# Attention's high halves made by ScalarE instead of VectorE, with smaller mask and column products

## The chip, the cores and the metric

The kernel is one program on all eight cores of one Trainium2 chip. Each core works on a whole image (two cores per image) and leaves its half of the channels; the cores don't exchange anything. The metric is the device time of the slowest core in microseconds, as a median over runs.

## The reference

The whole network has four layers on an input of (4, 128, 64, 64): a Mamba block, a convolution with made filters, attention followed by experts, and a two-way SSD followed by experts. The change is in the attention of the third layer. Its input `q` is a layer norm of the 4096 tokens with 128 channels each, and it is query, key and value at once:

```
sim = einsum('blh,bmh->blm', q, q) / sqrt(128)
sim = where(eye(L), -1e9, sim)          # a token does not attend to itself
attn = softmax(sim, axis=-1)
out = einsum('blm,bmh->blh', attn, q)
```

## The kernel before

Attention runs between a layer norm that leaves `q` as two f16 halves (`q_high`, `q_low`, and turned `v_high`, `v_low`, each f32 value being the sum of its halves) and the experts' own norm. Queries come in 8 blocks of 512, keys in 32 chunks of 128. Because keys and queries are the same, the matrix of exponentials is symmetric, so only the part with the key at or after the query block is computed: 144 steps `(i, m)`, query block `i` and key chunk `m`, row after row of blocks. Of each row the first four steps lie in the diagonal block; the others, 112 in all, are called far.

A step goes through four engines:

- TensorE, `scores`: three f16 products of 128x512 (L1729 to L1731) give the scores of 128 keys and 512 queries. In a step of the diagonal block a fourth product (L1735) adds -30000 on the diagonal; its moving operand is a 512 wide window of `strip`, a 128x896 tile with one slanted line of ones.
- ScalarE: one exponential (L1803) into `weight`, with the sum of the row in `row_sum`. At every eighth step up to the eighty-first it also issues two loads of the experts' weights.
- VectorE, `split_weight`: a cast to f16 gives the high half in `split` (L1817), a subtraction of f32 and f16 gives the low half (L1819). The cast may overwrite a slot of `split` (5 slots) only when the products of five steps before have read it and, for a far step, when its transpose has left.
- TensorE, `values`: three products with `v_high` and `v_low` (L1746, L1748 need the high half, L1751 the low half) into `out_ps`.

For a far step a DMA on SP's queue transposes both halves into `mirrored` (L1715). Four transposed steps make up an item group; each item is three products (`mirror`, L1764 to L1766), one item per step, from four steps behind the group's last step on. VectorE adds each finished group into `raw` (L1829, L1826). A row's last item comes seven steps into the next row, and the next group's first item only twelve steps into it, so four far steps in each row have no item. The row sums of the transposed part are the column sums of the far weights: GpSimd adds them up two steps at a time in `below_sum` (L1884 the first pair of a row, L1887 the others, 128x1024). When a row has ended, `column` (L1777) turns them into one value per query by products of one column with a constant vector, four chunks of 128 queries, both halves of the pair summed in PSUM; VectorE takes the result (L1844).

TensorE's order is written out: at iteration `g` the scores of step `g + 3`, the values of step `g`, the mirror item that is due, and the column of a row four steps after its end. ScalarE, VectorE and GpSimd each follow the steps in order. `weight` has 4 slots, and so have the scores' banks.

Of the kernel before, what the change touches and what calls it, by code (L numbers as in the profile page):

```python
# [11 lines left out]
F16 = mybir.dt.float16  # L12
# [1642 lines left out]
def build_attention(nc, const, q_high, q_low, v_high, v_low, masks, weights, raw, share):  # L1655
# [4 lines left out]
    DIAG = TILE - CH  # L1660
# [8 lines left out]
    def last(i):  # L1669
        return steps.index((i, KEYS - 1))  # L1670
# [7 lines left out]
    def sums_to(g):  # L1678
        return far.index(g) // 2 + 1
# [7 lines left out]
    with Part(nc, "at") as part:  # L1687
# [10 lines left out]
        (scores_done, exp_done, w_split, w_done, values_done, mirror_done, mirror_added, evicted, cleared, below_added,  # L1698
         column_done, column_taken, total_done, share_done) = part.sems(
            "scores_done exp_done w_split w_done values_done mirror_done mirror_added evicted cleared below_added "  # L1700
# [3 lines left out]
        with nc.Block() as block:  # L1704
# [16 lines left out]
            def _(pe):  # L1721
                def scores(g):

                    i, m = steps[g]
                    if g >= SCORES:
                        pe.wait_ge(exp_done, g - SCORES + 1)
                    keys, queries = chunk(m, CH), chunk(i)
                    at_diagonal = m // BLOCKS == i
                    nc.tensor.matmul(score_ps[g % SCORES][:], q_high[:, keys], q_low[:, queries], start=True, stop=False)  # L1729
                    nc.tensor.matmul(score_ps[g % SCORES][:], q_low[:, keys], q_high[:, queries], start=False, stop=False)  # L1730
                    last_one = nc.tensor.matmul(score_ps[g % SCORES][:], q_high[:, keys], q_high[:, queries],  # L1731
                                                start=False, stop=not at_diagonal)
                    if at_diagonal:

                        last_one = nc.tensor.matmul(score_ps[g % SCORES][:], never[:],  # L1735
                                                    strip[:, bass.ds(DIAG - m % BLOCKS * CH, TILE)], start=False, stop=True)
                    last_one.then_inc(scores_done, 1)
# [33 lines left out]
                def column(i):  # L1771

                    pe.wait_ge(below_added, sums_to(last(i)))
                    pe.wait_ge(evicted, i + 1)
                    for k in range(BLOCKS):
                        for h in range(2):
                            last_one = nc.tensor.matmul(out_ps[i % 2][:, k:k + 1], below_sum[:, h, chunk(k, CH)],  # L1777
                                                        const.mean[:, 0:1], start=(h == 0), stop=(h == 1))
                    last_one.then_inc(column_done, 1)
# [15 lines left out]
            def _(act):  # L1795
                act.wait_ge(cleared, 1)
                for g, (i, m) in enumerate(steps):
                    act.wait_ge(scores_done, g + 1)
                    if g >= SLOTS:
                        act.wait_ge(w_done, g - SLOTS + 1)  # L1800
                        if is_far(g - SLOTS):
# [3 lines left out]
                                         ).then_inc(exp_done, 1)  # L1805
                    if g % 8 == 0 and g // 8 < weights.EARLY:
                        weights.load(act, g // 8)

            @block.vector
            def _(dve):  # L1810
                def split_weight(g):
                    dve.wait_ge(exp_done, g + 1)
                    if g >= SPLITS:
                        dve.wait_ge(values_done, g - SPLITS + 1)
                        if is_far(g - SPLITS):
                            dve.wait_ge(turned[g % SPLITS], turns(g - SPLITS))
                    nc.vector.tensor_copy(split[:, g % SPLITS, 0, :], weight[:, g % SLOTS, :]).then_inc(w_split, 1)  # L1817
# [56 lines left out]
            def _(pool):  # L1874
                nc.gpsimd.memset(row_sum[:], 0.0).then_inc(cleared, 1)
                for f in range(0, len(far), 2):
# [8 lines left out]
                    else:  # L1885
                        pool.wait_ge(below_added, f // 2)
                        nc.gpsimd.tensor_tensor(below_sum[:], below_sum[:], terms, ALU.add).then_inc(below_added, 1)  # L1887


class Masks:  # L1890

    DIAG = TILE - CH
    NEVER, BELOW = -30000.0, -0.25

    def __init__(self, part):
        self.strip = part.sb("strip", [CH, self.DIAG + TILE], F16)
# [4 lines left out]
    def fill(self, nc, pool):  # L1901
# [5 lines left out]
                                base=-self.DIAG, pattern=[[1, self.strip.shape[1]]], channel_multiplier=-1  # L1907
# [1225 lines left out]
```

## Time and profile before

| | us |
|---|---|
| median of the runs | 2028.0 |
| the runs | 2019.2 to 2028.91 |
| the profiled execution | 2012.29 |
| its span on core 0, the slowest | 2010.5 |
| spans of the eight cores | 1999.1 to 2010.5 |
| TensorE busy over the span | 1751.4 (87%) |
| VectorE busy | 1567.6 (78%) |
| GpSimd busy | 1294.7 (64%) |
| ScalarE busy | 1149.4 (57%) |

The profile is one execution on its slowest core; times in it are from the span's start. The attention's steps lie from 1029 to 1347 us. A row of the grouped view gives an instruction's line, engine, operation, what it writes and reads, its shape and count, then busy us and the mean ns of one, and the idle time ahead of it with what ended it. PE is TensorE, PEld its weight loads, DVE is VectorE, ACT is ScalarE, POOL is GpSimd. A product's own time overlaps the next one's, so the spacing of starts is what it costs.

### The profile page before, as it was taken

How to read it: one execution, taken by the hardware profiler on the slowest of the kernel's cores; microseconds unless marked ns; L12 is line 12 of the kernel's file. 1: busy time of each engine (PE TensorE's matmuls, PEld its weight loads, DVE VectorE, ACT ScalarE, POOL GpSimd, SP SyncE). 2: the span in 40 equal slices, each digit the busy share in tenths (PEclk: the TensorE clock that was granted, in tenths of full speed). 3: DMA queues.
4: the chain of work that ended last, by engine and by line, in shares of the span. 5: the costliest groups of instructions: out<-in, count | busy, mean ns of one | idle time of the engine just before them, and what ended most of it. 6: DMA issues, size and time to landing. Idle time of an engine off the chain costs nothing. (4 is left out here: it accounts for less than half of the span.)

```text
span 2010.5 us, 23054 instructions; the slowest of 8 cores (1999.1 to 2010.5 us)
## 1 busy us (share of the span) xinstructions
PE 1751.4 (87%) x6782; PEld 805.6 (40%) x6782; DVE 1567.6 (78%) x1970; ACT 1149.4 (57%) x2146; POOL 1294.7 (64%) x872
## 2 busy tenths in 40 slices
PE   8888889898989898887889999988987889888778
PEld 3333333333333333333333344433554555555344
DVE  4899999999999999985789989876015777777341
ACT  4667767676777776642253333324027989999510
POOL 1699999999999999975944544322101666666310
PEclk9899999999999999998889999998997989999889
DMA  3444444444444444410048876432743224232064
GB/s 83 146 163 164 157 164 168 169 166 150 161 156 169 169 169 169 169 63 1 0 88 168 172 154 106 82 53 83 237 140 101 84 85 137 85 108 82 0 224 134
DMA packets 206091, 255.25 MB, mean 127 GB/s; under 512 B 134950, under 2 KB 161294, under 8 KB 187534
## 3 DMA queue, kind: packets, MB, share of 16 engines
q1 hardware_dynamic: 198458, 242.22, 39.7%
q10 hardware_dynamic: 7508, 11.56, 1.8%
q8 instruction: 55, 0.90, 0.2%
q14 instruction: 70, 0.57, 0.1%
HBM read 222.15 MB, written 2.23 MB: 112 GB/s over the span
## 5 line engine op out<-in xcount | busy, mean ns | idle before, releaser
L1172 DVE TENSOR_TENSOR_SCAN m_state<-m_fade_ps,m_carried,m_driven 128x512 f32<-128x512 f32 x512 | 620.2, 1261 | 12.1 <-ACT m_fade_ps L1077 11.5
L1254 POOL TENSOR_TENSOR m_seen<-m_state,m_c_wide 128x1024 f32<-128x1024 f32 x254 | 595.7, 2378 | 15.2 <-DVE m_state L1172 14.1
L951 PE MATMUL m_y_ps<-m_seen,k_ident 128*128 128x512 f32 x1024 | 487.5, 603 | 37.1 <-POOL m_seen L1254 37.1
L1077 ACT ACTIVATE m_fade_ps<-m_dt,m_decay 128x512 f32<-128x512 f32 x512 | 349.1, 689 | 225.7 <-DVE m_state L1172 224.7
L951 PEld LDWEIGHTS m_y_ps<-m_seen,k_ident 128*128 128x128 f32 x1024 | 186.7, 190 | 314.7 <-issue 207.7
L1160 DVE TENSOR_TENSOR m_driven<-m_dtu_ps,m_b_wide 128x1024 f32<-128x1024 f32 x192 | 229.5, 1196 | 0.9 <-DVE m_carried L1186 0.9
L1803 ACT ACTIVATE at_weight<-at_score_ps,aq_below 128x512 f32<-128x512 f32 x144 | 99.0, 687 | 204.7 <-PE at_score_ps L1731 150.6
L1220 POOL TENSOR_TENSOR m_driven<-m_dtu,m_b_wide 128x1024 f32<-128x1024 f32 x64 | 152.0, 2375 | 34.3 <-POOLq L274 34.3
L1887 POOL TENSOR_TENSOR at_below_sum<-at_below_sum,at_weight 128x1024 f32<-128x1024 f32 x49 | 121.7, 2484 | 73.3 <-ACT at_weight L1803 72.3
L1819 DVE TENSOR_TENSOR at_split<-at_weight,at_split 128x512 f16<-128x512 f32 x144 | 139.4, 968 | 4.9
L909 PE MATMUL m_pre_ps<-l_normed,m_wconv_t 128*128 128x512 f32 x240 | 123.6, 611 | 21.8 <-ACT m_u L1013 21.8
L1817 DVE CAST at_split<-at_weight 128x512 f16<-128x512 f32 x144 | 126.3, 877 | 11.7 <-ACT at_weight L1803 11.5
L2914 POOL TENSOR_TENSOR s_xdd<-s_xdt,b_scalars 128x256 f32<-128x256 f32 x64 | 54.5, 852 | 72.9 <-DVE s_xdt L2801 72.9
L2923 POOL TENSOR_TENSOR s_c_fade<-s_c_fade,s_c_t 128x256 f32<-128x256 f32 x64 | 47.7, 745 | 53.0 <-ACT s_c_fade L2707 53.0
L909 PEld LDWEIGHTS m_pre_ps<-l_normed,m_wconv_t 128*128 128x128 f32 x240 | 45.1, 193 | 84.3 <-issue 50.8
L2822 DVE SCALAR_TENSOR_TENSOR s_state<-s_state,b_scalars,s_state_ps 128x128 f32<-128x128 f32 x124 | 37.3, 341 | 51.3 <-PE s_y_ps L2585 51.3
L1884 POOL COPY at_below_sum<-at_weight 128x1024 f32<-128x1024 f32 x7 | 9.1, 1302 | 102.0 <-PE at_out_ps L1777 93.3
L1746 PE MATMUL at_out_ps<-at_split,aq_v_high 128*128 128x512 f16 x144 | 56.1, 389 | 14.9 <-DVE at_split L1817 14.9
L900 PE MATMUL m_pre_ps<-l_normed,m_wgate_t 128*128 128x512 f32 x60 | 35.2, 671 | 36.1 <-ACT m_gate L1038 25.3
L1751 PE MATMUL at_out_ps<-at_split,aq_v_high 128*128 128x512 f16 x144 | 55.9, 388 | 9.3 <-DVE at_split L1819 7.5
L2992 POOL MEMSET s_mix<- 1x128 f32 x1 | 0.2, 195 | 94.5 <-POOLq L274 94.5
L1729 PE MATMUL at_score_ps<-aq_q_low,aq_q_high 128*128 128x512 f16 x144 | 56.5, 393 | 2.8 <-PEq L274 2.8
(511 smaller groups left out, 3467.0 us busy)
## 6 DMA issues: line engine op xcount, KB each, us to landing
m_b_wide<-rows_dram SPq DMA_DIRECT2D x64, 1024.0 KB, 7.5
m_c_wide<-rows_dram SPq DMA_DIRECT2D x64, 1024.0 KB, 5.8
f_ring<-in_L_ffn_weight SPq DMA_DIRECT2D x70, 512.0 KB, 9.6
f_ring<-in_L_ffn_weight ACTq DMA_DIRECT2D x22, 512.0 KB, 4.8
s_wide<-sf_rows SPq DMA_DIRECT2D x8, 1024.0 KB, 5.1
s_wide<-sb_rows SPq DMA_DIRECT2D x8, 1024.0 KB, 5.1
f_ring<-in_L_ffn_weight SPq DMA_DIRECT2D x32, 256.0 KB, 6.2
s_pairs<-sf_rows SPq DMA_DIRECT2D x16, 256.0 KB, 6.2
```

The source lines that it names most:

```text
L909: last = nc.tensor.matmul(pre_ps[:], wconv_t[v][:, h, k, :], normed[:, bass.ds(t * TILE + k, TILE)], start=(k == 0), stop=(ends and t > 0))
L951: nc.tensor.matmul(y_ps[h][:], const.ident[:], seen[:, n % AHEAD, h, :], start=False, stop=(n == NS - 1)).then_inc(y_done, 1)
L1077: nc.scalar.activation(ring_bank(q, n, h)[:], dt[q % 2][:, h, :], ACT.Exp, scale=decay[:, h, n:n + 1]).then_inc(fade_done, 1)
L1160: nc.vector.tensor_tensor(driven[:, s % DRIVES, :, :], dtu_ps[:], b_wide[g % 2][:, s % ROWS, :].unsqueeze(1).to_broadcast([CH, HALVES, TILE]),
L1172: nc.vector.tensor_tensor_scan(state[:, n % AHEAD, h, :], ring_bank(q, n, h)[:], driven[:, s % DRIVES, h, :], carried[q % 2][:, h, n:n + 1 ...
L1220: nc.gpsimd.tensor_tensor(driven[:, s % DRIVES, :, :], dtu[q % 2][:], b_wide[g % 2][:, s % ROWS, :].unsqueeze(1).to_broadcast([CH, HALVES, ...
L1254: nc.gpsimd.tensor_tensor(seen[:, n % AHEAD, :, :], state[:, n % AHEAD, :, :], c_wide[g % 2][:, s % ROWS, :].unsqueeze(1).to_broadcast([CH ...
L1729: nc.tensor.matmul(score_ps[g % SCORES][:], q_high[:, keys], q_low[:, queries], start=True, stop=False)
L1803: nc.scalar.activation(weight[:, g % SLOTS, :], score_ps[g % SCORES][:], ACT.Exp, bias=below[:, 0:1], scale=1.0 / math.sqrt(CH), accum_out ...
L1817: nc.vector.tensor_copy(split[:, g % SPLITS, 0, :], weight[:, g % SLOTS, :]).then_inc(w_split, 1)
L1819: nc.vector.tensor_tensor(split[:, g % SPLITS, 1, :], weight[:, g % SLOTS, :], split[:, g % SPLITS, 0, :], ALU.subtract).then_inc(w_done, 1)
L1887: nc.gpsimd.tensor_tensor(below_sum[:], below_sum[:], terms, ALU.add).then_inc(below_added, 1)
```

## The change

ScalarE makes the high half by a copy right after its exponential, with the waits that VectorE's cast had; VectorE keeps the subtraction. The mask product covers only the 128 columns that hold the diagonal, and `strip` is 128x128. GpSimd joins the two halves of `below_sum` after the last pair of a row, and `column` makes one product per chunk of 128 queries in place of two.

```diff
--- before.py
+++ after.py
@@ -1657,7 +1657,6 @@
 
     KEYS = TOK // CH
     BLOCKS = TILE // CH
-    DIAG = TILE - CH
     steps = [(i, m) for i in range(TPB) for m in range(BLOCKS * i, KEYS)]
     far = [g for g, (i, m) in enumerate(steps) if m // BLOCKS > i]
     pairs = [(i, j) for i in range(TPB) for j in range(i + 1, TPB)]
@@ -1695,9 +1694,9 @@
         out_ps = [part.ps(f"out_ps{k}", [CH, TILE]) for k in range(2)]
         mirror_ps = [part.ps(f"mirror_ps{k}", [CH, TILE]) for k in range(2)]
         strip, never, below = masks.strip, masks.never, masks.below
-        (scores_done, exp_done, w_split, w_done, values_done, mirror_done, mirror_added, evicted, cleared, below_added,
+        (scores_done, exp_done, w_split, w_done, values_done, mirror_done, mirror_added, evicted, cleared, below_added, below_joined,
          column_done, column_taken, total_done, share_done) = part.sems(
-            "scores_done exp_done w_split w_done values_done mirror_done mirror_added evicted cleared below_added "
+            "scores_done exp_done w_split w_done values_done mirror_done mirror_added evicted cleared below_added below_joined "
             "column_done column_taken total_done share_done")
         turned = [part.sem(f"turned{k}") for k in range(SPLITS)]
 
@@ -1732,8 +1731,8 @@
                                                 start=False, stop=not at_diagonal)
                     if at_diagonal:
 
-                        last_one = nc.tensor.matmul(score_ps[g % SCORES][:], never[:],
-                                                    strip[:, bass.ds(DIAG - m % BLOCKS * CH, TILE)], start=False, stop=True)
+                        last_one = nc.tensor.matmul(score_ps[g % SCORES][:, chunk(m % BLOCKS, CH)], never[:], strip[:],
+                                                    start=False, stop=True)
                     last_one.then_inc(scores_done, 1)
 
                 def values(g):
@@ -1770,12 +1769,11 @@
 
                 def column(i):
 
-                    pe.wait_ge(below_added, sums_to(last(i)))
+                    pe.wait_ge(below_joined, i + 1)
                     pe.wait_ge(evicted, i + 1)
                     for k in range(BLOCKS):
-                        for h in range(2):
-                            last_one = nc.tensor.matmul(out_ps[i % 2][:, k:k + 1], below_sum[:, h, chunk(k, CH)],
-                                                        const.mean[:, 0:1], start=(h == 0), stop=(h == 1))
+                        last_one = nc.tensor.matmul(out_ps[i % 2][:, k:k + 1], below_sum[:, 0, chunk(k, CH)],
+                                                    const.mean[:, 0:1], start=True, stop=True)
                     last_one.then_inc(column_done, 1)
 
                 for g in range(AHEAD):
@@ -1803,18 +1801,18 @@
                     nc.scalar.activation(weight[:, g % SLOTS, :], score_ps[g % SCORES][:], ACT.Exp,
                                          bias=below[:, 0:1], scale=1.0 / math.sqrt(CH), accum_out=row_sum[:, i, m:m + 1]
                                          ).then_inc(exp_done, 1)
+                    if g >= SPLITS:
+                        act.wait_ge(values_done, g - SPLITS + 1)
+                        if is_far(g - SPLITS):
+                            act.wait_ge(turned[g % SPLITS], turns(g - SPLITS))
+                    act.wait_ge(exp_done, g + 1)
+                    nc.scalar.activation(split[:, g % SPLITS, 0, :], weight[:, g % SLOTS, :], ACT.Copy).then_inc(w_split, 1)
                     if g % 8 == 0 and g // 8 < weights.EARLY:
                         weights.load(act, g // 8)
 
             @block.vector
             def _(dve):
                 def split_weight(g):
-                    dve.wait_ge(exp_done, g + 1)
-                    if g >= SPLITS:
-                        dve.wait_ge(values_done, g - SPLITS + 1)
-                        if is_far(g - SPLITS):
-                            dve.wait_ge(turned[g % SPLITS], turns(g - SPLITS))
-                    nc.vector.tensor_copy(split[:, g % SPLITS, 0, :], weight[:, g % SLOTS, :]).then_inc(w_split, 1)
                     dve.wait_ge(w_split, g + 1)
                     nc.vector.tensor_tensor(split[:, g % SPLITS, 1, :], weight[:, g % SLOTS, :],
                                             split[:, g % SPLITS, 0, :], ALU.subtract).then_inc(w_done, 1)
@@ -1885,15 +1883,18 @@
                     else:
                         pool.wait_ge(below_added, f // 2)
                         nc.gpsimd.tensor_tensor(below_sum[:], below_sum[:], terms, ALU.add).then_inc(below_added, 1)
+                    if m == KEYS - 2:
+                        pool.wait_ge(below_added, f // 2 + 1)
+                        nc.gpsimd.tensor_tensor(below_sum[:, 0, :], below_sum[:, 0, :], below_sum[:, 1, :], ALU.add
+                                                ).then_inc(below_joined, 1)
 
 
 class Masks:
 
-    DIAG = TILE - CH
     NEVER, BELOW = -30000.0, -0.25
 
     def __init__(self, part):
-        self.strip = part.sb("strip", [CH, self.DIAG + TILE], F16)
+        self.strip = part.sb("strip", [CH, CH], F16)
         self.never = part.sb("never", [CH, CH], F16)
         self.below = part.sb("below", [CH, 1])
         self.made = part.sem("masks_made")
@@ -1904,7 +1905,7 @@
         nc.gpsimd.memset(self.below[:], self.BELOW).then_inc(self.made, 1)
         pool.wait_ge(self.made, 3)
         nc.gpsimd.affine_select(out=self.strip[:], in_=self.strip[:], compare_op=ALU.not_equal, fill=1.0,
-                                base=-self.DIAG, pattern=[[1, self.strip.shape[1]]], channel_multiplier=-1
+                                base=0, pattern=[[1, CH]], channel_multiplier=-1
                                 ).then_inc(self.made, 1)
         nc.gpsimd.affine_select(out=self.never[:], in_=self.never[:], compare_op=ALU.not_equal, fill=self.NEVER,
                                 base=0, pattern=[[-1, CH]], channel_multiplier=1).then_inc(self.made, 1)
```

## Rows read from the trace of the kernel before

**Rows 1.** Stretches, core 0: busy us (instructions) by engine, granted clock, DMA share, GB/s.

```profile
1028.00:1346.00 318.00, 292.54 (x1340) 131.30 (x1341) 278.65 (x331) 112.13 (x288) 131.80 (x58) 0.97 0.67 130
1028.00:1034.00 6.00, 4.71 (x14) 1.80 (x15) 2.13 (x5) 1.59 (x5) 0.99 (x2) 0.57 0.31 80
1118.00:1121.00 3.00, 1.08 (x6) 0.23 (x4) 2.96 (x3) 0.78 (x2) 2.31 (x1) 1.00 0.47 87
1122.00:1125.00 3.00, 3.00 (x8) 1.06 (x7) 2.93 (x5) 0.78 (x2) 1.32 (x1) 0.50 0.87 161
```

**Rows 2.** Order of time, TensorE, the stage's beginning and end: start us, us.

```profile
1029.29 0.59 PE L1729 MATMUL at_score_ps<-aq_q_low,aq_q_high 128*128 128x512 f16 x1 [2.79 <-PEq L274]
...
1343.26 1.84 PE L1777 MATMUL at_out_ps<-k_mean,at_below_sum 128*128 128x1 f32 x16
1344.96 0.38 PE L1764 MATMUL at_mirror_ps<-at_mirrored,aq_v_high 128*128 128x512 f16 x1
...
1346.68 0.38 PE L1766 MATMUL at_mirror_ps<-at_mirrored,aq_v_high 128*128 128x512 f16 x1
```

**Rows 3.** Waits, 1025 to 1360 us: us in total, times, longest us.

```profile
POOL at_below_sum L1884 <- PE at_out_ps L1777: 93.3, 6, 16.6
...
PEld at_out_ps L1751 <- DVE at_split L1819: 23.8, 31, 2.6
PEld at_out_ps L1746 <- DVE at_split L1817: 23.7, 21, 2.4
```

**Rows 4.** Order of time, 1111 to 1122 us, all engines: start us, us.

```profile
1111.94 0.92 ACTq L2038 DMA_DIRECT2D f_ring<-in_L_ffn_weight  x2
...
1114.86 2.78 DVE L1819 TENSOR_TENSOR at_split<-at_weight,at_split 128x512 f16<-128x512 f32 x1
...
1117.97 2.34 POOL L1887 TENSOR_TENSOR at_below_sum<-at_below_sum,at_weight 128x1024 f32<-128x1024 f32 x1 [0.89 <-ACT at_weight L1803]
...
1118.16 2.44 DVE L1817 CAST at_split<-at_weight 128x512 f16<-128x512 f32 x1
1118.35 0.38 PE L1731 MATMUL at_score_ps<-aq_q_high 128*128 128x512 f16 x1
1118.77 0.69 ACT L1803 ACTIVATE at_weight<-at_score_ps,aq_below 128x512 f32<-128x512 f32 x1 [0.87 <-PE at_score_ps L1731]
1119.35 0.19 ACT L1803 ACTIVATION_READ_ACCUMULATOR at_weight<-at_score_ps,aq_below 128x1 f32 x1
...
1120.65 0.10 PEld L1746 LDWEIGHTS at_out_ps<-at_split,aq_v_high 128*128 128x128 f16 x1 [2.41 <-DVE at_split L1817]
...
1121.24 0.42 DVE L1817 CAST at_split<-at_weight 128x512 f16<-128x512 f32 x1
...
1121.69 0.69 DVE L1819 TENSOR_TENSOR at_split<-at_weight,at_split 128x512 f16<-128x512 f32 x1
```

**Rows 5.** Grouped instructions by shape, 999 to 1347 us.

```profile
L1819 DVE TENSOR_TENSOR at_split<-at_weight,at_split 128x512 f16<-128x512 f32 x144 | 139.4, 968 | 4.9
L1817 DVE CAST at_split<-at_weight 128x512 f16<-128x512 f32 x144 | 126.3, 877 | 11.7 <-ACT at_weight L1803 11.5
...
L1384 POOL TENSOR_TENSOR lr_even<-lr_even,fr_raw 128x512 f32<-128x512 f32 x2 | 2.5, 1268 | 0.0
...
L1948 ACT ACTIVATE aq_q_high<-ar_q_in 128x512 f16<-128x512 f32 x4 | 2.5, 628 | 1.3 <-DVE ar_q_in L408 1.3
```

**Rows 6.** The transposed tile, 1110 to 1150 us, its last row.

```profile
DMA to landing us min/median/max: 3.1/3.8/10.5
```

**Rows 7.** Order of time, GpSimd, behind the filling of the masks.

```profile
1013.64 1.16 POOL L1954 TENSOR_TENSOR aq_q_low<-ar_q_in,aq_q_high 128x512 f16<-128x512 f32 x1 [7.35 <-ACT aq_q_high L1948]
```

**Rows 8.** Grouped instructions of ScalarE, 100 to 900 us.

```profile
L1077 ACT ACTIVATE m_fade_ps<-m_dt,m_decay 128x512 f32<-128x512 f32 x489 | 334.0, 689 | 223.3 <-DVE m_state L1172 222.7
L1089 ACT ACTIVATE m_carried<-m_state 128x4 f32<-128x4 f32 x123 | 24.2, 197 | 0.0
...
L1043 ACT ACT_TABLE_LOAD x14 | 18.0, 1283 | 0.3
```

## The prediction, made before the changed kernel was run

> **What bounds the kernel now.** I first looked for the stage. The grouped instructions put every changed line between 1029 and 1347 us, in attention; the chain that ended last lies wholly in the last experts' products and says nothing of it, so the stage must be read by itself.
>
> The stretches [rows 1] show what a stage with two nearly full engines looks like: over 318 us TensorE is busy 292.5 and VectorE 278.7. Which of them sets the pace? TensorE's own pace is seen at the stage's end, where from 1344.96 to 1346.68 it starts a product every 0.215 us, nine of them [rows 2]. Its account of the stage, from the first product at 1029.29 to the last at 1346.68, 317.6 us with its issue:
> - wide products: 144 steps x 6, 112 mirror items x 3 and 32 masks, 1232 in all, x 0.215 = 264.9
> - seven columns, each 16 one-column products in 1344.96 - 1343.26 = 1.70 us [rows 2]: 11.9
> - a mean granted clock of 0.97 over 318 us [rows 1]: 3% of it, 9.5
> - the rest, 31.3, is waiting.
>
> The waits [rows 3] agree with the last term: TensorE's weight loads wait 23.8 us for the low half and 23.7 us for the high half, both made by VectorE, 52 times in all. Each such wait is longer than the slip of the products by about 0.33 us (the wait of 2.41 us before 1120.65 [rows 4] is a slip of 1120.65 - 1118.35 - 0.22 = 2.08), so 47.5 - 52 x 0.33 = 30.3 us. No wait of any size is put down to ScalarE or a DMA.
>
> Why is VectorE late? The groups [rows 5] give the cast 877 ns mean and the subtraction 968, but undisturbed ones take 0.42 and 0.69 us and start 0.45 apart [rows 4], 1.14 for both. The difference is GpSimd: its addition starts at 1117.97 and takes 2.34 us; the cast that starts at 1118.16 takes 2.44 and ends just after it. At 1114.86 a subtraction, with 2.78 us, does the same. So whichever VectorE instruction of these two kinds meets an addition stands until its end. In the stage that is (0.877 - 0.42 + 0.968 - 0.69) x 144 = 106 us of VectorE over 56 GpSimd operations, 1.9 each. Two steps with their casts and subtractions (2.3) and one addition (2.3) cost VectorE up to 4.6 us; two steps cost TensorE 18 x 0.215 = 3.9 with mirror items, 2.6 without. This is the bound: VectorE behind GpSimd, worst in the four steps of each row that have no mirror item (1118 to 1121 is one such place: TensorE busy 1.08 of 3 us [rows 1]).
>
> **The cast moved to ScalarE.** It removes 144 casts from VectorE: 144 x 0.877 = 126 us busy, of which 66 were standing. It adds to ScalarE 144 copies; the nearest row is its own f32 to f16 copy of the same size, 628 ns (L1948) [rows 5]. An exponential occupies ScalarE for 0.58 + 0.19 = 0.77 us (1118.77 and 1119.35) [rows 4], so a step costs it 0.77 + 0.63 = 1.4 us, and 0.9 more in the eleven steps that issue expert weights [rows 4]. TensorE's step is 1.94 with an item, 1.29 without; ScalarE is below it except in four steps of a row, where it loses 0.5 us, less than its lead. The copy isn't on the critical path as long as this lead lasts. The lead: scores run three steps ahead. Without items the high half is wanted about 3 x 1.29 = 3.9 us after its scores, the low half 0.43 later, 4.3. Exponential, copy and subtraction take 0.77 + 0.63 + 0.69 = 2.1. Slack is 2.2 us, with items 4.
>
> What queues behind the copy: it waits for the products and the transpose of five steps before, and the next exponential and the weight issues stand behind it on ScalarE; TensorE's scores wait for those exponentials four steps on. In the trace that transpose is never what VectorE waited for; in the window where it lands latest the median is 3.8 us, the longest 10.5 [rows 6].
>
> **What is left of the stall.** The subtractions still meet GpSimd. In a row's four steps without items VectorE has 2 x (2.34 + 2 x 0.69) + 0.69 for a mirror's addition = 8.1 us, TensorE 5.2; of the deficit of 2.9 the slack takes 2.2. I take 1 us for each of six rows, and 1 for the start: 7 of 30 stay, 23 go. Bounds: all 30 go; or half, 15, if the subtractions inherit the collisions the casts had. I take a value near the first because VectorE's 4.6 us for two steps fall to 3.7, below TensorE's 3.9.
>
> This collision is what the Trainium skill (SBUF — State Buffer, "Who interferes with whom") describes: the casts take the port pair shared with GpSimd, and a subtraction with two inputs in SBUF also contends with any GpSimd instruction that reads SBUF. By that page the change frees only one of the two kinds; the subtraction of 2.78 us agrees. What it would mean here is the first of the other cases below.
>
> **Columns.** Eight products instead of sixteen: 7 x 0.85 = 6.0 us off TensorE. They stand in TensorE's stream back to back, so all of it counts (at worst 5, if the first load shows). The added joining of halves costs GpSimd an addition of 128x512, 1.27 us (L1384) [rows 5], 7 times, where it is idle (it waits 93.3 us for columns [rows 3]); it ends more than two steps before the column, four steps behind the row, asks for it. If that cover were gone it would cost up to 7 x 1.27 = 9.
>
> **Mask.** 32 products of 512 columns become 128. The trace has no such f16 product. The one-column products follow each other every 0.106 us [rows 2], with f32 weights that load longer than f16 ones, so the price lies between 0.1 and the 0.215 of now; nearer the first, since the width falls by four: 32 x 0.115 = 3.7 us off, at the least 0. The Trainium skill (TensorE: Matmul & The Clock Gate, "Back-to-back issue gap") has about 81 ns for a stream of load and product at 128 columns; by it this would be 4.3. Filling the smaller strip is shorter for GpSimd, which right behind it waits 7.35 us for ScalarE [rows 7]: worth nothing.
>
> **Clock.** The stage starts low (0.57 over 6 us, 2.6 us lost) and keeps that. The other 6.9 us are lost in short stretches at 1.2 GHz; at 1118 to 1121 the clock is 1.00 while TensorE stands, and at 1122 to 1125 it is 0.50 though TensorE is full [rows 1]. If standing causes the drop, fewer stalls give some of it back; I take half, 3.4 (0 to 6.9).
>
> **Sum.** 23 + 6.0 + 3.7 + 3.4 = 36 us off 317.6. Nothing after the stage depends on its absolute time: the weights it loads early are issued by step, and the next loads come after it. The profiled execution took 2012.3 us with a span of 2010.5; the runs' median, 2028.0, is 0.8% above it. Scaled, 2028.0 x (1 - 36/2012.3) = 1992 us. Faster or slower means here by over 0.5%, about 10 us, which is about what a measurement of this kernel can tell from no change.
>
> **The other cases.**
> - *The subtractions inherit the collisions.* For it: the addition starts as soon as the second exponential ends, and always before the subtraction of that step, which now comes 0.63 later. Against it: the slack, and that a pair now fits. Gain 15 + 6 + 3.7 + 0 = 25, time 2003. Chance 0.20.
> - *ScalarE's copy stands for transposes.* A fully collided subtraction ends 0.63 + 2.3 + 0.69 = 3.6 us after the copy starts, then the landing L; the copy five steps on can't start sooner than 3.6 + L. It beats TensorE's present pace, 317.6/144 = 2.2 us a step or 11 for five, only from L = 7.4. Single landings over 7.4 would cost about 1 us each: ten of them leave a gain of 25. Were L 8.5 throughout, 112/5 x 1.1 = 25 us would be lost in place of the gain: 2053, slower. Only the longest, 10.5, speaks for it, the median of 3.8 against. 0.10 for the mild form at 2003, 0.03 for the slow one.
> - *Copy and exponential don't share a table.* Each step would load twice, 144 x 2 x 1.283 = 370 us: 2400. Against it: from 100 to 900 us, 123 copies by L1089 stand among 489 exponentials, and the loads belong to lines of other functions (14 at L1043 and as many at each of three more) [rows 8]. 0.01.
> - *The gain is hidden.* VectorE wasn't what TensorE waited for, only mask and columns count: 9.7 us off, 2018. The waits speak against it. 0.04.
> - The forecast has 0.62.
>
> The forecast's bounds are 15 + 6 + 0 + 0 = 21 and 30 + 6 + 3.7 + 6.9 = 47 us off: 2007 to 1981. The median of before itself moved by 0.4% (2019.2 to 2028.9), so I widen to 1977 to 2012; it leaves out the last case, the slow one and some of the edges. Chances: faster 0.92 (forecast, first case, mild second), same 0.05, slower 0.03.
>
> **What would show it.** Right: the copy's group at about 0.63 us, x144, on ScalarE; the subtractions still up to 2.8; waits of TensorE for either half below 12 us; columns of 8 in about 0.85 us; masks spaced by 0.1; the stage 282 us from first to last product. Wrong: ScalarE's copies waiting for a DMA or for products, a subtraction mean above 1.3 us with TensorE's waits at 15 or more, table loads in the stage, or a mean clock below 0.97.

## The result, and the profile after

The changed kernel took 0.9739 of the time before, with an interval of 0.9701 to 0.9776: 2.6% faster, or 2028.0 x 0.9739 = 1975 us. The four executions behind it took 1970 to 1976 us; those before in the same comparison 2019 to 2029. (Executions in which a whole die ran at a lower clock are left out of the ratio.) The forecast was 1992, its range began at 1977. The direction was right, and so was what bounds the stage; the time was missed, by 17 us, and by 2 at the edge of the range.

The profiled executions stand closer: 2012.3 before, 1971.0 after, 41.3 us or 2.05%. Why the two comparisons differ is told with the experiments.

The gain lies in the stage. From the first to the last product of attention, by core: 317.4, 314.6, 317.0, 315.1, 317.2, 317.1, 315.2 and 317.0 us before; 273.9, 273.6, 272.1, 272.4, 273.9, 272.0, 278.4 and 273.2 after. The medians are 317.0 and 273.4, 43.6 apart. What comes behind the stage takes 658 to 666 us in both.

Windows of the changed kernel's core 0, with the columns of [rows 1]:

```profile
1028.00:1307.00 279.00, 270.19 (x1288) 125.20 (x1288) 200.98 (x192) 197.01 (x432) 144.04 (x65) 0.99 0.76 148
1028.00:1034.00 6.00, 3.86 (x11) 1.52 (x12) 2.26 (x4) 1.85 (x4) 1.49 (x2) 0.50 0.15 36
```

VectorE, busy 279 of 318 us in [rows 1], is now busy 201 of 279, and ScalarE 197. Neither is near full. TensorE is busy 270 of 279, and the granted clock is 0.99: the slow start is there (0.50, which is 1.2 GHz), the short falls to 0.50 later in the stage are gone. Before there were four on core 0, each some 3.4 us long:

```profile
1046.80:1050.20 3.40, 3.40 (x10) 1.21 (x8) 3.33 (x6) 0.78 (x2) 1.25 (x1) 0.50 0.99 188
1121.90:1125.30 3.40, 3.40 (x10) 1.23 (x9) 3.33 (x5) 0.78 (x2) 1.62 (x1) 0.50 0.83 153
1183.30:1186.70 3.40, 3.25 (x8) 1.15 (x9) 3.26 (x8) 0.47 (x1) 0.00 (x0) 0.51 1.12 317
1316.50:1319.90 3.40, 3.40 (x9) 1.21 (x8) 3.30 (x7) 0.78 (x2) 0.00 (x0) 0.50 0.82 150
```

The eight cores had 30 such falls in the stage before and have none after.

The changed kernel's waits, 1025 to 1320 us (us in total, times, longest), against [rows 3]:

```profile
POOL at_below_sum L1882 <- PE at_out_ps L1775: 65.4, 6, 11.6
DVE at_split L1817 <- ACT at_split L1809: 53.6, 53, 4.8
ACT at_split L1809 <- DMA at_mirrored<-at_split: 11.2, 7, 4.2
PEld at_out_ps L1750 <- DVE at_split L1817: 9.5, 14, 1.4
```

TensorE's waits for the two halves were 47.5 us in 52 waits; 9.5 in 14 are left for the low half, and 0.2 for the high one. VectorE now waits 53.6 us for ScalarE's copy, that is, it has time to spare. ScalarE's copies do wait for transposes, 7 times.

Its groups by shape, 1020 to 1310 us, against [rows 5]:

```profile
L1817 DVE TENSOR_TENSOR at_split<-at_weight,at_split 128x512 f16<-128x512 f32 x144 | 176.5, 1254 | 54.3 <-ACT at_split L1809 53.6
L1885 POOL TENSOR_TENSOR at_below_sum<-at_below_sum,at_weight 128x1024 f32<-128x1024 f32 x49 | 121.3, 2476 | 47.8 <-ACT at_weight L1801 46.7
...
L1809 ACT ACTIVATE at_split<-at_weight 128x512 f16<-128x512 f32 x144 | 90.7, 630 | 26.7 <-DMA at_mirrored<-at_split 11.2 <-ACT at_weight L1801 0.8 <-PE at_out_ps L1750 0.5
...
L1888 POOL TENSOR_TENSOR at_below_sum<-at_below_sum 128x512 f32<-128x512 f32 x7 | 10.8, 1550 | 0.5
```

Read the first line twice. The subtraction did not get cheaper by the change, it went from 968 ns to 1254. By the forecast's own price of 0.69 us undisturbed, the subtractions stood (0.968 - 0.69) x 144 = 40 us before and (1.254 - 0.69) x 144 = 81 after. They did inherit collisions with GpSimd; but no cast queues behind them any more.

One such place, in order of time (a row with x2 holds two instructions):

```profile
1042.50 2.35 POOL L1885 TENSOR_TENSOR at_below_sum<-at_below_sum,at_weight 128x1024 f32<-128x1024 f32 x1 [1.76 <-ACT at_weight L1801]
1042.52 0.63 ACT L1809 ACTIVATE at_split<-at_weight 128x512 f16<-128x512 f32 x1
...
1043.18 2.82 DVE L1817 TENSOR_TENSOR at_split<-at_weight,at_split 128x512 f16<-128x512 f32 x2 [0.70 <-ACT at_split L1809]
...
1045.46 0.39 PE L1750 MATMUL at_out_ps<-at_split,aq_v_high 128*128 128x512 f16 x1 [0.93 <-DVE at_split L1817]
```

Addition and copy start together; the copy runs at its full speed beside GpSimd. The row of VectorE holds two subtractions; by a price of 0.69 for the second, the first lasted from 1043.18 to 1045.31, past the end of the addition at 1044.85, and TensorE loses a microsecond. Five slips like this, of 0.75 to 1.1 us, lie between 1045 and 1058, all in the first row and three of them before its first mirror item at 1052.4; later there is one of 0.7.

This is core 0. On core 6, the slowest core of this execution with its stage of 278.4 us, TensorE also stood for a transpose:

```profile
1084.06 0.63 ACT L1809 ACTIVATE at_split<-at_weight 128x512 f16<-128x512 f32 x1 [5.22 <-DMA at_mirrored<-at_split]
...
1084.74 0.39 PE L1745 MATMUL at_out_ps<-at_split,aq_v_high 128*128 128x512 f16 x1 [1.61 <-ACT at_split L1809]
```

ScalarE's copy waited 5.22 us for the transpose of five steps before, more than the lead covers, and TensorE lost 1.61.

TensorE on core 0 in order of time: a mask and a column. The column's four products with f32 operands are recorded as eight, as the eight of before were as sixteen.

```profile
1088.38 0.22 PE L1734 MATMUL at_score_ps<-aq_strip,aq_never 128*128 128x128 f16 x1
1088.44 0.38 PE L1745 MATMUL at_out_ps<-at_split,aq_v_high 128*128 128x512 f16 x1
...
1101.56 0.95 PE L1775 MATMUL at_out_ps<-k_mean,at_below_sum 128*128 128x1 f32 x8
1102.37 0.38 PE L1728 MATMUL at_score_ps<-aq_q_low,aq_q_high 128*128 128x512 f16 x1
```

The mask takes 0.06 us of TensorE's order (0.05 or 0.06 in 30 of the 32, 0.11 in two), the column 0.81.

### The profile page after: what moved, and what is told of

It is laid out like the page before. It is cut to its first block and busy times, and to the rows that moved or that the text cites. A ratio compares the mean times of both kernels' runs of the same rounds, so it can differ in the third digit from the quotient of the medians.

```text
span 1969.2 us, 22950 instructions; the slowest of 8 cores (1960.4 to 1969.2 us)
## 1 busy us (share of the span) xinstructions
PE 1727.8 (88%) x6726; PEld 798.6 (41%) x6726; DVE 1483.8 (75%) x1826; ACT 1231.1 (63%) x2290; POOL 1306.3 (66%) x879
## 5 line engine op out<-in xcount | busy, mean ns | idle before, releaser
L1172 DVE TENSOR_TENSOR_SCAN m_state<-m_fade_ps,m_carried,m_driven 128x512 f32<-128x512 f32 x512 | 622.3, 1273 | 11.9 <-ACT m_fade_ps L1077 11.3
L951 PEld LDWEIGHTS m_y_ps<-m_seen,k_ident 128*128 128x128 f32 x1024 | 187.4, 190 | 313.3 <-issue 209.5
L1817 DVE TENSOR_TENSOR at_split<-at_weight,at_split 128x512 f16<-128x512 f32 x144 | 172.6, 1224 | 68.2 <-ACT at_split L1809 67.1
L1809 ACT ACTIVATE at_split<-at_weight 128x512 f16<-128x512 f32 x144 | 90.7, 630 | 47.2 <-DMA at_mirrored<-at_split 32.7
L2924 POOL TENSOR_TENSOR s_c_fade<-s_c_fade,s_c_t 128x256 f32<-128x256 f32 x64 | 47.5, 742 | 51.9 <-ACT s_c_fade L2708 51.9
```

Of the source, the lines that this page charges most:

```text
L951: nc.tensor.matmul(y_ps[h][:], const.ident[:], seen[:, n % AHEAD, h, :], start=False, stop=(n == NS - 1)).then_inc(y_done, 1)
L1172: nc.vector.tensor_tensor_scan(state[:, n % AHEAD, h, :], ring_bank(q, n, h)[:], driven[:, s % DRIVES, h, :], carried[q % 2][:, h, n:n + 1 ...
L1809: nc.scalar.activation(split[:, g % SPLITS, 0, :], weight[:, g % SLOTS, :], ACT.Copy).then_inc(w_split, 1)
L1817: nc.vector.tensor_tensor(split[:, g % SPLITS, 1, :], weight[:, g % SLOTS, :], split[:, g % SPLITS, 0, :], ALU.subtract).then_inc(w_done, 1)
```

## The experiments

Line numbers in the experiments' rows are those of their own kernels, a few lines off. A ratio is against runs of the kernel before on the same chip. Three chips were used, here A, B and C, and they differ: on A, TensorE's granted clock is 0.81 in short pieces all through the stage, in every kernel; on B and C there are cores whose stage holds no such piece, called undisturbed here, and these are what is compared there. In what follows a stand is a time in which TensorE waits, a fall is one of the short times at 1.2 GHz, and a stretch is a long time at 0.81. Dots in the edits stand for lines left out.

### The parts, one at a time

Two kernels, on chip A: the move of the cast alone, and the rest alone.

```diff
 # move alone: before, and
+    ...                                            # ScalarE: the waits that the cast had
+    act.wait_ge(exp_done, g + 1)
+    nc.scalar.activation(split[:, g % SPLITS, 0, :], weight[:, g % SLOTS, :], ACT.Copy).then_inc(w_split, 1)
-    ...                                            # VectorE: the same waits
-    nc.vector.tensor_copy(split[:, g % SPLITS, 0, :], weight[:, g % SLOTS, :]).then_inc(w_split, 1)
 # rest alone: the mask on 128 columns, the joined halves and the column of 8; the cast stays on VectorE
```

> The high half moves to ScalarE; mask of 512 columns and sixteen one-column products stay as before. Theory A (the stage's gain of 43.5 us is TensorE's waits for VectorE going from 31 to about 5.5 us, the low-clock loss from 9.5 to 2.6, columns 6.2 and masks 5.1): this alone takes 26 + 7 = 33 us off the stage, 317 to about 284 from first to last product, and the mean granted clock in the stage rises to 0.99. Theory B (the clock went up for another reason, such as fewer products): only 26 off, the clock stays at 0.97. Theory C (timed runs show 53 us, so 10 us come from outside the stage): the ratio lies 0.5% below what the stage's length gives.

Measured: ratio 0.992 (0.9906 to 0.9934); stage 303 to 311 us at a mean clock of 0.89 to 0.91, TensorE's waits for the halves 3.7 to 6.7 us.

> Narrow masks and joined columns, the cast stays on VectorE. Theory A: 11.3 us less work for TensorE, of which the part in stretches where VectorE sets the pace is lost again: 5 to 10 us off the stage, waits for VectorE longer than before, the clock still 0.97. Theory B: the clock rises to 0.99 here, and the stage loses 15 or more.

Measured: ratio 0.9993 (0.9967 to 1.0018); stage 313 to 324 at 0.87 to 0.92, waits 33 to 40.

The waits fall near nothing only with the move. But on this chip the clock takes a tenth of everything, so that the sizes say little; neither stage reached the length expected of it. The same two kernels on chip C:

> The kernel of e1 again, to find cores without a stretch at a granted clock of 0.81 in the stage. On such cores theory A gives 273 + 11.3 (the wider masks and the doubled columns back) = 284 us from first to last product, waits for both halves at 5 to 10 us, no stretch at 0.5 after the first 6 us. If the gain of the clock needed the narrow masks and columns as well, drops to 0.5 stay and it is 288 or more.

Measured: 1986.2 us at best, and in that execution no 0.81 on any core; stage 283.0 to 285.1, median 284.0, clock 0.99, no fall, waits 7.2 to 10.6 us. That is 33 off 317, where 33 were expected.

> The kernel of e2 again, for cores without a stretch at 0.81. Theory A: VectorE sets the pace, so of the 11.3 us of TensorE's work saved only a part shows: 306 to 312 us against 317, waits for VectorE as before or longer (47 us and more), three or four drops to 0.5. Had the parts simply added, it would be 305.7.

Measured: ratio 0.9955 (0.9919 to 0.9991); the cores without a piece at 0.81 need 309.4 to 313.3, median 309.5, at 0.96 to 0.97. That is 7.5 off 317, of the 5.1 + 6.2 = 11.3 that masks and columns save TensorE. The waits of its core 6:

```profile
PEld at_out_ps L1751 <- DVE at_split L1818: 28.8, 37, 2.6
PEld at_out_ps L1746 <- DVE at_split L1816: 18.8, 17, 2.4
```

That is 47.6 us here and 47.6 to 52.1 on the six cores, against 41.5 to 47.5 on the eight of the kernel before ([rows 3] has 47.5): a TensorE that asks sooner waits longer for the same VectorE. Falls follow too, four to six on a core, where three or four were expected. Core 1 has four and waits 52.1 us, core 6 has six and waits 47.6, and both stages are as long, 309.5 and 309.4: what TensorE loses to the clock it no longer waits. Only with the bound gone do the 11.3 count in full: 284 - 273 = 11.

### Is it GpSimd that holds VectorE?

The theory says that the cost of the casts was GpSimd's hold on VectorE. The rival says that two instructions a step were simply too many for VectorE, whoever runs beside it. So GpSimd's copies and additions are cut to one column of each half. These kernels leave out nearly all of the column sums.

```diff
+    nc.gpsimd.memset(below_sum[:], 0.0).then_inc(cleared, 1)
+    ...
-    nc.gpsimd.tensor_copy(below_sum[:], terms).then_inc(below_added, 1)
+    nc.gpsimd.tensor_copy(below_sum[:, :, 0:1], terms[:, :, 0:1]).then_inc(below_added, 1)
-    nc.gpsimd.tensor_tensor(below_sum[:], below_sum[:], terms, ALU.add).then_inc(below_added, 1)
+    nc.gpsimd.tensor_tensor(below_sum[:, :, 0:1], below_sum[:, :, 0:1], terms[:, :, 0:1], ALU.add).then_inc(below_added, 1)
```

In the kernel before, on chip A:

> The kernel before with GpSimd's copies and additions cut to one column of each half, so the column sums are left out; everything else, the casts on VectorE too, stays. If VectorE's standing behind GpSimd is the whole cause of the waits (theory A), casts take 0.42 and subtractions 0.69 us throughout, VectorE has 1.14 us per step against TensorE's 1.94, and the stage loses as much as with the cast moved: 31 + 7 = 38 us off, to about 280, clock 0.99. If VectorE is late for its own work (rival), less than 15 off.

Measured: ratio 0.9877 (0.9854 to 0.99); stage 295 to 309 at 0.90 to 0.94, waits 1 to 6 us. In the changed kernel:

> The changed kernel with GpSimd's copies and additions cut to one column of each half, so the column sums are left out. Theory A: the remaining waits of about 5 us for the low half go, and ScalarE's waits for the transposes (11 to 33 us by core) shrink since the subtractions leave sooner; the stage goes from 273.5 to 268 or 269. Rival: what remains is the transposes' doing, and the stage stays at 272 or more.

Measured: ratio 0.9879 (0.9842 to 0.9916), stage 288 to 301 at 0.88 to 0.92, waits 4 to 9. No core is undisturbed, so that the 268 or 269 expected stay untested. What it does show is whose the subtractions' 81 us are:

```profile
L1817 DVE TENSOR_TENSOR at_split<-at_weight,at_split 128x512 f16<-128x512 f32 x144 | 99.4, 690 | 126.2 <-ACT at_split L1809 126.1
```

Without GpSimd's data every subtraction takes 0.68 to 0.69 us, 690 ns in the mean where it was 1254. And the first of the two on chip C:

> The kernel of e5 again (the kernel before with GpSimd's copies and additions cut to one column of each half, column sums left out), for cores without a stretch at 0.81. Theory A: TensorE's own pace, 264.9 + 11.9 + 2.6 for the slow start + about 1 = 280 us against 317, no drop to 0.5, with the cast still on VectorE. If it stays above 290, VectorE was late for its own work too.

Measured: ratio 0.9799 (0.9722 to 0.9877); stage 280.9 to 287.2, median 282.5, clock 0.99 on all cores, no fall, waits 2.9 to 11.3 us. Its groups on core 0:

```profile
L1819 DVE TENSOR_TENSOR at_split<-at_weight,at_split 128x512 f16<-128x512 f32 x144 | 99.7, 692 | 4.9
L1817 DVE CAST at_split<-at_weight 128x512 f16<-128x512 f32 x144 | 61.0, 424 | 53.6 <-ACT at_weight L1803 31.8 <-DMA at_mirrored<-at_split 20.2
...
L1889 POOL TENSOR_TENSOR at_below_sum<-at_below_sum,at_weight 128x2 f32<-128x2 f32 x49 | 16.1, 329 | 145.1 <-ACT at_weight L1803 145.1
```

With both instructions still on VectorE, they fall to 424 and 692 ns, the undisturbed durations of [rows 4], and the stage falls by 34.5 us, as much as by the move (33). The rival is out: VectorE is not too slow for cast and subtraction, it is slow beside GpSimd. The Trainium skill (SBUF — State Buffer, "Who interferes with whom") names both kinds of contention, and the trace agrees for both: cast and subtraction each lose it. By the same page ScalarE's copy is outside of it, and 630 ns beside the additions, as 628 in [rows 5], agrees too.

### The same kernels again: where do 17 us come from?

The changed kernel on chip B, and the kernel before beside it:

> The changed kernel once more, beside the others of this set. In the runs of e1, e2, e5 and e6 the granted clock in the stage was 0.88 to 0.94, through stretches at 0.81 that neither first trace has. Theory A (the chip, not the kernel, sets whether dense products are throttled): on such a chip the stage has no more waiting than in the first trace, but its clock is 0.89 to 0.92, the stage takes 293 to 300 us instead of 273.5, and the ratio is 0.985 to 0.99; on a chip that grants 0.99 the ratio is 0.974 to 0.98. Rival (the first ratio of 0.974 holds everywhere): 0.974 here too, whatever the clock.

Measured: ratio 0.9913 (0.9856 to 0.9969), where the first comparison had 0.9739. One execution holds both kinds of core. Core 0, then core 4, with the columns of [rows 1]:

```profile
1034.00:1290.00 256.00, 255.47 (x1082) 112.19 (x1081) 169.89 (x157) 172.95 (x375) 124.08 (x55) 0.88 0.74 148
1050.00:1100.00 50.00, 50.00 (x194) 20.73 (x193) 33.35 (x28) 31.31 (x68) 27.57 (x12) 0.81 0.92 185
```

```profile
1034.00:1290.00 256.00, 253.12 (x1215) 117.56 (x1213) 190.20 (x176) 186.64 (x410) 143.64 (x63) 1.00 0.82 157
1050.00:1100.00 50.00, 49.99 (x240) 23.14 (x239) 34.70 (x34) 33.79 (x76) 28.03 (x12) 1.00 0.96 185
```

Both TensorEs are full from 1050 to 1100; the one has 194 products in these 50 us, the other 240, a ratio of 0.81, the granted clock. On cores 0 to 3 this stretch begins at 1037 or 1038 and lasts 162 us; their stage takes 298.1 to 299.1 us, that of cores 4 to 7 272.0 to 273.9. A stretch costs 26. The theory that the chip sets the clock holds only in part: four of this chip's cores had one and four had none, in the same execution.

> The kernel before once more, for its trace on this chip. Theory A: if the stage of the changed kernel is throttled here, this one is too, but less, as its TensorE stands more: 0.93 to 0.97 and a stage of 317 to 325 us. On a chip that grants 0.99 to the changed kernel the stage here shows 0.97 and 317 us.

Measured: 2046.5 us in one run; four cores undisturbed at 314.6 to 317.1 us, four with a stretch at 328.1 to 331.0 and a clock of 0.89, more than the 317 to 325 expected. Core 2, then core 0:

```profile
1034.00:1290.00 256.00, 233.94 (x1066) 102.98 (x1065) 234.66 (x267) 91.88 (x236) 118.66 (x50) 0.98 0.72 143
1050.00:1100.00 50.00, 45.63 (x207) 19.38 (x206) 48.67 (x55) 17.58 (x46) 25.13 (x10) 1.00 0.81 177
```

```profile
1034.00:1290.00 256.00, 247.25 (x1023) 106.81 (x1021) 213.96 (x254) 87.96 (x228) 112.02 (x48) 0.87 0.70 138
1050.00:1100.00 50.00, 50.00 (x191) 20.67 (x190) 43.94 (x51) 16.33 (x42) 24.57 (x10) 0.81 0.88 177
```

Here 207 products stand against 191, only 8% fewer: at full clock this TensorE has gaps (45.6 of 50 busy, VectorE 48.7), at 0.81 the gaps close, and VectorE is late no more. The waits for the halves fall from 41.5-46.0 to 26.7-31.3 us, the stage rises by 12 between the medians: a stretch costs 12. (On core 0 it comes in three pieces, of 77, 65 and 14 us, with a fall to 0.50 between them.) So the change is worth 44 us in a stage without a stretch and 30 in one with it.

The executions fit this. On chip C those of the kernel before take 2026.6 to 2033.9 us, eight of them, where some pair of cores has a mean clock near 0.94, and 2014.7, 2016.5 and 2017.0 in the three where no core is below 0.953. The changed kernel's cores need 1955 to 1975 at 0.953 or more, and mostly 1984 to 2000 near 0.945. The pairs are cores 0-1, 2-3, 4-5 and 6-7, and which pair has it changes from one execution to the next, in every kernel. A mean clock near 0.94 doesn't say where in the kernel the stretch lies. On chip B, cores 4 and 5 of the kernel before had theirs from 198 us on, far ahead of attention, with a stage of 317.0 and 314.6; cores 6 and 7 had three, from 197, 730 and 1061. The first profiled executions, before and after, have none on any core, in the stage or outside it. What brings a stretch was not found.

### Does a stand of TensorE bring the short falls to 1.2 GHz?

In the changed kernel, on chip B, TensorE is made to wait seven times for a chain of 20 tiny fillings on GpSimd.

```diff
+    PAUSES = [last(i) + 3 for i in range(TPB - 1)]    # TensorE, behind the values of such a step:
+    if g in PAUSES:
+        pe.wait_ge(pause_over, CHAIN * (PAUSES.index(g) + 1))
+    ...
+    for n in range(CHAIN):                             # GpSimd, CHAIN = 20
+        nc.gpsimd.memset(idle[:], 0.0).then_inc(pause_over, 1)
+        pool.wait_ge(pause_over, CHAIN * i + n + 1)
```

> The changed kernel with TensorE made to stand seven times, once near each row's end, for a chain of twenty small fills on GpSimd (about 2 us and more each). If standing for 2 us is what brings the clock down to 1.2 GHz (theory A: the four drops of the first trace of before each followed such a stand), drops to 0.5 return behind most of the pauses, and the stage grows by 7 x (2 to 3) us plus about 1.5 us for each drop, 25 in all. If the drops had another cause, the stage grows by the pauses alone, 14 to 20, and no stretch at 0.5 follows them.

Measured, on its four cores without a piece at 0.81 (0 to 3): stage 306.6, 312.7, 312.7 and 306.0 us, 34 to 40 more than 272.5, where 25 were expected. One pause on core 0, and windows around it:

```profile
1097.95 3.08 POOL L1883 MEMSET at_idle<- 128x1 f32 x20 [7.83 <-ACT at_weight L1806]
...
1101.08 0.39 PE L1766 MATMUL at_mirror_ps<-at_mirrored,aq_v_high 128*128 128x512 f16 x1 [3.36 <-POOL at_idle L1883]
```

```profile
1099.00:1102.00 3.00, 0.92 (x5) 0.46 (x6) 0.06 (x1) 0.00 (x0) 1.29 (x13) 1.00 0.35 64
1103.00:1105.00 2.00, 2.00 (x7) 0.87 (x5) 0.22 (x1) 1.01 (x3) 0.00 (x0) 0.50 0.29 56
1028.00:1336.00 308.00, 279.09 (x1287) 127.60 (x1288) 196.54 (x187) 197.11 (x432) 156.79 (x206) 0.96 0.69 134
```

The clock is 1.00 in the stand and 0.50 from 1102.4 on, with TensorE full again: the picture of [rows 1] at 1118 and 1122. The seven stands, of 3.2 to 3.9 us, are followed by such a fall in 5 cases on core 0 and in 23 of 28 on the four cores; it begins between 0.9 us before the stand's end and 1.3 after it. On core 0 the stands themselves are 23.8 us, so about 10 of the 34 are what follows them, and the mean clock falls from 0.99 to 0.96. In the changed kernel no stand was followed by one; the longest was 1.6 us, on core 6. So a stand can bring the fall: that is shown.

In the kernel before, all 30 falls of the eight cores begin between 0.3 us before and 1.5 us after the end of a stand of 1.7 to 2.3 us. But 18 of the 48 stands of that length were followed by none, and the length doesn't say which: on core 0, of the three of 1.93 us, the one that ended at 1183.45 had a fall beside it and those that ended at 1236 and 1280 had none. The two kernels of chip C that take the stands away, by the move or by GpSimd's data, have no fall; the longest stand left in them, one of 1.95 us, had none behind it either. What else decides it was not tested.

### Can the rest of the collisions be had?

In the changed kernel, on chip B: additions of one step each in place of two, so that each is shorter and no joining is needed; then, on chip C, the same with a sixth slot for the halves, so that ScalarE's copy waits for a transpose of six steps before.

```diff
-    for f in range(0, len(far), 2):
+    for f in range(len(far)):
     ...
-        terms = weight[:, bass.ds(g % SLOTS, 2), :]
+        terms = weight[:, g % SLOTS, :]
     ...
 # and in the second kernel
-    SLOTS, SPLITS, TURNED = 4, 5, 3
+    SLOTS, SPLITS, TURNED = 4, 6, 3
```

> The changed kernel with GpSimd adding one step at a time (112 operations of 128x512, about 1.27 us) in place of two steps (56 of 128x1024, 2.4 us and 7 joins). A subtraction then stands at most 1.27 us behind GpSimd, and the copy on ScalarE covers half of it: subtractions below 1.0 us mean (1.22 before this edit), TensorE's waits for the low half from 7 to 17 us by core to below 4, 3 to 5 us off the stage. Rival: twice as many meetings cost as much, and nothing changes.

Measured: undisturbed cores 270.4 to 274.0 us; additions 1.47 to 1.49 us each, subtractions 1.18 to 1.20 in place of 1.22 to 1.26. A gain of 1 to 2 us in the stage, where 3 to 5 were expected, with subtractions below 1.0. Halving the addition cuts the longest subtraction from 2.9 to 1.8 us and doubles the number of additions that it can meet.

> The changed kernel with GpSimd's sums step by step, as in e10, and six slots of split halves in place of five, so ScalarE's copy waits for the transpose of six steps before. ScalarE's waits for transposes (7 to 33 us by core) fall below 5, and with them what is left of TensorE's waits: 269 to 270 us on cores without a stretch at 0.81, 2 to 3 less than the changed kernel. If those waits were covered by the lead anyway, it is 271 as in e10.

Measured: ratio 0.975 (0.9674 to 0.9825), undisturbed cores 270.4 to 273.2, median 271.2: against the 270.4 to 274.0 of the kernel with five slots the sixth brings nothing that can be seen. ScalarE still waits 0.5 to 24 us, by core, for transposes, and TensorE notices a little of it: the two cores with 24 and 16 us have stages of 273.2, the two with 2.6 and 0.5 have 270.5 and 270.4. Neither kernel is told apart from the changed one by its time.

## Why the prediction missed, step by step

The account of the forecast, made again for core 0 after (1030.14 to 1303.97, with the last product's issue 274.0 us): 1200 wide products x 0.215 = 258.0; 32 masks x 0.056 = 1.8; columns 7 x 0.81 = 5.7; 1% of clock, 2.7; the rest, 5.8, is waiting.

| term | forecast, us off | measured |
|---|---|---|
| waiting, 31.3 to 5.8 | 23 | 25.5 |
| clock, 9.5 to 2.7 | 3.4 | 6.8 |
| masks | 3.7 | 5.1 |
| columns | 6.0 | 6.2 |
| stage | 36 | 43.6 |

The granted clock is given to two digits, so waiting and clock could each be off by 1.4 to 1.6, one against the other. The falls settle it: four of some 3.4 us at half clock, [rows 1] and the windows above, are 6.8 us, and all are gone. The masks are counted at 0.056 though two of them took 0.107, which is 0.1 us in all.

- *The bound.* Right: VectorE behind GpSimd. Taking the cast away (33 us) and taking GpSimd's data away (34.5) give the same; with either, the falls to 1.2 GHz are gone and the waits are 3 to 11 us. Waiting gave 25.5 back, 2.5 more than forecast.
- *The stall's rest.* Seven of 30 taken as left, 5.8 there. The place was wrong: the forecast had about 1 us in each of six rows, and 1 at the start. On core 0 five slips of the first row make 4.3 us, and in all the later rows there is one of 0.7.
- *Columns, joining.* Right to 0.2 us. The joining took 1.55 us, not 1.27, and nobody waits for it.
- *Mask.* The step that took 0.1 us from the one-column products with f32 weights was mis-sized; the product of 128 columns with f16 weights takes 0.056. The 81 ns of the Trainium skill (TensorE: Matmul & The Clock Gate, "Back-to-back issue gap"), by which the estimate would have been 4.3, is nearer, but the measurement is below it as well.
- *Clock.* The first failed term. The forecast saw a fall after a stand and took half of 6.9; all of it came back, 6.8. The half had no row behind it. Each fall of before lies beside a stand of 1.7 us or more, and the stands that would be left were forecast at about 1 us; the trace of before had stands of 1.6 us and less with no fall behind them, so that the whole 6.9 could have been read from it.
- *The scale.* The second failed step, and the larger one: "Scaled, 2028.0 x (1 - 36/2012.3)". It took the 16 us between the profiled execution and the median as a factor common to both kernels. On chips B and C, where each core's span and clock can be read, differences of this size come with a pair of cores at a mean clock near 0.94, which in the traces is a stretch at 0.81. The changed kernel's four executions have no such pair: no core is below 0.956. The four terms rightly sized would have given 2028.0 x (1 - 43.6/2012.3) = 1984, inside the range; the 9 us from there to 1975 are put down to the mixture of executions, and which executions a comparison draws is chance. That is inferred and not shown, as the executions of the kernel before in the first comparison have no record by core. On chip B the ratio lay on the other side, 0.9913, which fits a stretch that costs the changed kernel 26 us and the kernel before 12. The 2.05% between the two profiled executions, with no 0.81 in either, is what the change itself is worth; some 0.6 of the 2.6% came with the draw.
- *Subtractions inherit the collisions.* This case's mechanism came true, 40 us of standing became 81, and its price did not: the slack of 2.2 us a step holds it.
- *ScalarE's copy stands for transposes.* It does, 11.2 us in 7 waits on core 0 and 32.7 in 14 on core 6. The lead covers all of it on core 0 and not on core 6, whose stage is 5 us longer than the median and which was the slowest core: a wait of 5.22 us stood TensorE for 1.61. So the mild form came true there, at a fraction of the 11 us that it was priced at.
- *Separate tables; gain hidden.* Neither: no table load in the stage, and mask and columns alone give 7.5 of 43.6. (The case with tables is a slower one, so with its 0.01 "slower" should have been 0.04 and "same" 0.04; nothing hangs on it.)

## What to carry to other kernels

An instruction that stands behind another engine's is costed by what else is in its engine's queue: taking one of two such instructions away removed the stall though the other one then stood twice as long, and a shortening of the unstalled engine (masks, columns) paid in full only after that. If a stall is followed by a fall of the clock, count the fall with the stall, and see whether the stands that remain are as long as the shortest that it followed. And before a difference is scaled from a profile to timed runs, look at the span and clock of each core: what separates the two may be a stretch of slow clock, which here cost a full engine twice what it cost one with gaps.

## What the hardware showed beyond that

- A stretch, mostly of about 160 us, at a granted clock of 0.81 came to pairs of neighbouring cores (0-1, 2-3, 4-5, 6-7) in six of the eight traces of chips B and C, in this stage and outside it. A full TensorE lost 26 us by it, one that waits for VectorE 12.
- Of 28 stands of TensorE of 3.2 to 3.9 us 23 were followed by some microseconds at 1.2 GHz, of the 48 of 1.7 to 2.3 us in the kernel before 30, of the shorter ones there and of all in the changed kernel (up to 1.6 us) none.
- A product of 128 columns behind one of 512, both f16, costs TensorE 0.056 us.
- ScalarE's copy of 128x512 beside GpSimd's additions is as fast as alone, 630 ns; GpSimd's own addition of 128x512 is not: 1.47 to 1.55 us beside the subtractions, against 1.27 in [rows 5], where VectorE is idle.
